# Scales of the late FFN weight units copied across partitions by TensorE, in a Mamba-2 block with a quantized FFN on eight cores

**Profile.** The page is one execution under the profiler, slowest core; times in us unless marked ns, Lnnn a source line. Parts: engine busy times, 40 slices in busy tenths (PEclk is TensorE's granted clock), DMA queues, the critical chain, the costliest instruction groups (busy, mean ns, idle before and its releaser), DMA issues.

```text
span 520.0 us, 8544 instructions; the slowest of 8 cores (507.2 to 520.0 us)
## 1 busy us (share of the span) xinstructions
PE 435.0 (84%) x2880; PEld 243.2 (47%) x2880; DVE 400.1 (77%) x614; ACT 379.3 (73%) x607; POOL 377.0 (72%) x244
## 2 busy tenths in 40 slices
PE   0688897999999989999999999999998873052685
PEld 0534444455555545554555555455555432051563
DVE  3576686899998999999897879788888664465762
ACT  5373895989997997899899889898978851234330
POOL 5392582898899699969979986997787893433330
PEclk9988998999999999999999999999999986566998
DMA  8633382358336443934564452554242305998800
GB/s 200 195 103 89 115 229 75 122 151 270 115 130 223 143 163 99 294 98 161 157 175 129 137 181 86 177 185 164 87 160 83 109 14 154 286 301 297 264 3 21
DMA packets 25591, 79.90 MB, mean 154 GB/s; under 512 B 5246, under 2 KB 6056, under 8 KB 25548
## 3 DMA queue, kind: packets, MB, share of 16 engines
q1 hardware_dynamic: 25548, 79.35, 49.2%
HBM read 78.79 MB, written 0.54 MB: 153 GB/s over the span
## 4 chain that ended last, share of the span: by engine, by line
PE 46%; DVE 14%; ACT 10%; DMA 10%; POOL 10%; issue 8%; SPq 1%; POOLq 0%; ACTq 0%; DVEq 0%
PE bank L388 14%; PE bank L389 13%; PE bank L390 13%; POOL wr L1421 5%; DMA sst<-sgu 3%; PE bank L493 3%; DVE wst L1196 3%; DMA wst<-w_in 3%; DVE hid L1044 3%; DMA sst<-sdn 2%; POOL mh L1428 1%; ACT wr L740 1%; ACT hid L765 1%; DVE hid L1233 1%; ACT yhl L857 1%
## 5 line engine op out<-in xcount | busy, mean ns | idle before, releaser
L1421 POOL TENSOR_TENSOR wr<-wst,wr 128x1024 bf16<-128x1024 f32 x104 | 224.3, 2173 | 33.7 <-ACT wr L740 33.7
L1044 DVE SCALAR_TENSOR_TENSOR hid<-bank,cparam,hid 128x511 f32<-128x511 f32 (+2 forms) x192 | 143.0, 746 | 29.8 <-ACT hid L765 25.1
L388 PE MATMUL bank<-hT,wr 128*128 128x512 bf16 (+1 forms) x320 | 117.1, 370 | 6.4 <-DVE hid L1044 3.8
L389 PE MATMUL bank<-hT,wr 128*128 128x512 bf16 (+1 forms) x320 | 116.9, 369 | 0.0
L390 PE MATMUL bank<-hT,wr 128*128 128x512 bf16 (+1 forms) x320 | 116.6, 368 | 0.0
L740 ACT ACTIVATE wr<-wst 128x1024 bf16<-128x1024 f32 x104 | 108.8, 1055 | 6.4 <-DMA wst<-w_in 6.4
L1437 POOL TENSOR_TENSOR x<-x2f,x 128x512 bf16<-128x512 f32 x48 | 55.5, 1158 | 40.5 <-ACT x L838 40.5
L765 ACT ACTIVATE hid<-bank,cparam 128x512 f32<-128x512 f32 x64 | 49.7, 776 | 24.0 <-PE bank L390 23.4
L388 PEld LDWEIGHTS bank<-hT,wr 128*128 128x128 bf16 x320 | 31.7, 99 | 40.4 <-DVE hid L1044 6.5
L390 PEld LDWEIGHTS bank<-hT,wr 128*128 128x128 bf16 x320 | 31.7, 99 | 35.2 <-issue 2.2
L389 PEld LDWEIGHTS bank<-hT,wr 128*128 128x128 bf16 x320 | 31.7, 99 | 31.4 <-issue 1.8
(11 more groups left out here) (256 smaller groups left out, 945.0 us busy)
## 6 DMA issues: line engine op xcount, KB each, us to landing
wst<-w_in SPq DMA_DIRECT2D x72, 512.0 KB, 4.1
wst<-w_out SPq DMA_DIRECT2D x32, 512.0 KB, 3.3
sst<-sgu SPq DMA_DIRECT2D x14, 512.0 KB, 8.5
wst<-wgu SPq DMA_DIRECT2D x10, 512.0 KB, 8.5
wst<-wdn SPq DMA_DIRECT2D x7, 512.0 KB, 7.3
sst<-sdn SPq DMA_DIRECT2D x7, 512.0 KB, 6.5
fst<-wgu SPq DMA_DIRECT2D x4, 512.0 KB, 6.8
hid<-x SPq DMA_DIRECT2D x4, 256.0 KB, 4.3
```

Source lines behind the costliest of these rows:

```text
L388: pe.matmul(out_ap, a_hi, b_hi, start=first, stop=False)
L389: pe.matmul(out_ap, a_hi, b_lo, start=False, stop=False)
L1044: dve.scalar_tensor_tensor(out=o, in0=src, scalar=cparam[:, g, i, 3 - d:4 - d], in1=o, op0=ALU.mult, op1=ALU.add).then_inc(S["dve_tap"] if ...
L1421: pool.tensor_tensor(wr[:, 1, n % RS, :], wst[:, RAW_AT["unit", n] % RW, :], wr[:, 0, n % RS, :], ALU.subtract).then_inc(S["pool_Wl"], 1)
```

**Starting point.**

- three runs: 518.1, 519.12, 585.18 us
- the profiled execution: 521.72 us, span of its slowest core 520.0 us
- spans of the cores: 507.2 to 520.0 us
- busy, share of the span: PE 84%, DVE 77%, ACT 73%, POOL 72%
- 440 to 450 us: PE 0.00 of 10 us busy, DVE 4.70, ACT 2.11, POOL 4.84, DMA share 0.97
- 460 to 470 us: PE 7.40 of 10 us busy, granted clock 0.78
- first layer norm done; low part of x1: 433.66 us; 435.49 us, 0.69 us long

**Reference program.**

```python
def dequantize(imatrix, scales, zeros, group_size, out_dtype):
    rs = jnp.repeat(scales, group_size, axis=0)
    rz = jnp.repeat(zeros, group_size, axis=0)
    return ((imatrix - rz) * rs).astype(out_dtype)      # groups of 128 rows, int32 weights

def ffn(x):                                             # x [.., 512], inner width 1792
    gate = silu(x @ dequantize(gate_w, gate_s, gate_z))
    up = x @ dequantize(up_w, up_s, up_z)
    return (gate * up) @ dequantize(down_w, down_s, down_z)

x = layernorm(x + mamba2(x))        # norm, projection, causal conv, chunked state, gated norm, out
x = layernorm(x + ffn(x))
```

**Change tried.** Units 0 to 3 are prepared where they were; their scales now land in the place of the unit's own split weights. The scales of all units are split into three bfloat16 parts, stored, and loaded as 63 rows (`scales`). For each of units 4 to 20 and each half of 512 columns, TensorE multiplies a 63 x 128 matrix, which has ones in the three rows of that unit, with those rows, so that the scale stands on all partitions of a PSUM bank; VectorE multiplies the integers from there, half by half. There are two such banks at a time. Eleven units have three raw buffers of their own, and ten stay on the ring of five, so that units 4 to 11 can be loaded without a wait for another FFN unit. Eight of the 17 late low parts are on VectorE, where there were five. All 17 late units are prepared behind the first norm and ahead of the first FFN product. The order of the last periods is written out; the order of the work in them stays.

```diff
+ON_RING = [7, 8, 9, 10, 11, 15, 16, 17, 18, 19]
-LO_ON_DVE = [f < NE or f in (8, 11, 14, 17, 20) for f in range(NFU)]
+LO_ON_DVE = [f < NE or f in (6, 8, 10, 12, 14, 16, 18, 20) for f in range(NFU)]
+BESIDE = [f for f in range(NFU) if f not in ON_RING]
+WITH_SUMS = list(range(11, NFU))
...
+    def scale_bank(f, half):
+
+        return (bB if half else bL[1]) if f in WITH_SUMS else bP[half]
...
             def load_ffn(f):
...
-                sem = ld_f if f < NE else ld_w[RAW_AT["ffn", f] % RW]
-                sp.dma_start(raw_unit(f).bitcast(I32), src[row, :, :]).then_inc(sem, 16)
-                if f >= RSC:
-                    sp.wait_ge(S["dve_dq"], f - RSC + 1)
-                sp.dma_start(sst[:, f % RSC, :], sc[row:row + 1, :].broadcast_to([P, U])).then_inc(ld_sc[f % RSC], 16)
+                sp.dma_start(raw_unit(f).bitcast(I32), src[row, :, :]).then_inc(raw_loaded(f)[0], 16)
+                if f < NE:
+                    sp.dma_start(early_scale(f), sc[row:row + 1, :].broadcast_to([P, U])).then_inc(ld_sc[f % 2], 16)
...
-                    if (kind, b) == ("p", 0) and 0 <= a - 1 < NE:
+                    if (kind, b) == ("p", 0) and 0 <= a - 1 < ON_RING[0]:
                         load_ffn(a - 1)
...
+            def scale_rows(f):
+
+                for half in range(2):
+                    n = 2 * (f - NE) + half
+                    if f == NE:
+                        pe.wait_ge(S["ld_sp"], 16 * 3)
+                        pe.wait_ge(S["act_pick"], 3)
+                        pe.wait_ge(S["dve_conv"], NC * G)
+                        pe.wait_ge(S["act_gate"], 2 * G)
+                    elif f == WITH_SUMS[0]:
+                        pe.wait_ge(S["dve_yg"], 2 * G)
+                        pe.wait_ge(S["dve_acc"], G)
+                    else:
+                        pe.wait_ge(S["dve_dqh"], n - 1)
+                    pe.matmul(scale_bank(f, half)[:, :], pick_unit[:, unit_row(f), :], scales[:, half * HALF:(half + 1) * HALF],
+                              start=True, stop=True).then_inc(S["pe_sc"], 1)
...
+            x1_transposed()
+            x1_sums()
+            scale_rows(4)
...
+            scale_rows(20)
             gate_up(0)
             gate_up(1)
...
+            x1_hi()
             group_sums_hi(0, bT_[1][0:NR, 0:P])
-            prepare(next(places))
...
+            ffn_hi(4)
...
+            ffn_hi(20)
             silu_hidden(0)
...
             def scaled(f):
...
-                dve.wait_ge(ld_sc[f % RSC], 16 * (f // RSC + 1))
-                dve.tensor_tensor(raw_unit(f), raw_unit(f).bitcast(I32), sst[:, f % RSC, :], ALU.mult).then_inc(S["dve_dq"], 1)
+                    for half in range(2):
+                        dve.wait_ge(S["pe_sc"], 2 * (f - NE) + half + 1)
+                        us = slice(half * HALF, (half + 1) * HALF)
+                        dve.tensor_tensor(raw[:, us], raw[:, us].bitcast(I32), scale_bank(f, half)[:, :], ALU.mult
+                                          ).then_inc(S["dve_dqh"], 1)
...
+            x1_normed()
+            x1_lo()
             group_sums_lo(0, bT_[1])
-            late()
...
+            scaled(4)
+            scaled(5)
+            scaled(6)
+            ffn_lo(6)
+            scaled(7)
+            scaled(8)
+            ffn_lo(8)
...
+            scaled(19)
+            scaled(20)
+            ffn_lo(20)
+            hidden(0)
+            hidden_lo(0)
...
             ln_rstd("dve_ln1", 3, "pool_r1")
-            prepare(sum(FFN_LATE))
+            ffn_lo(4)
+            ffn_lo(5)
+            ffn_lo(7)
+            ffn_lo(9)
...
+            ffn_lo(19)
             ln_rstd("dve_fin", 4, "pool_r2")
```

More of the change, by code:

```diff
@@ L64 @@
 RW = 5
-RSC = 3
+RF = 3
 RS = 8
@@ L188, in program @@
     yout = sb("yout", [P, D])
+    scales = yout[0:NS, :].bitcast(BF16)
     xt = hid[:, 1, 0:KD, :]
@@ L370, in _ @@
                         load_exponents(a + 1)
-                    if (kind, b) == ("p", 0) and 0 <= a - 1 < NE:
+                    if (kind, b) == ("p", 0) and 0 <= a - 1 < ON_RING[0]:
                         load_ffn(a - 1)
[L373 to L379, removed]
+            load_ffn(7)
+            load_ffn(8)
+            load_ffn(9)
+            load_ffn(10)
+            load_ffn(11)
+            load_zero_terms()
+            load_ffn(12)
+            load_ffn(13)
+            load_ffn(14)
+            load_ffn(15)
+            load_ffn(16)
+            load_ffn(17)
+            load_ffn(18)
+            load_ffn(19)
+            load_ffn(20)
             sp.wait_ge(S["dve_out"], 1)
@@ new lines, in x1_transposed, with ffn_ready, group_rows @@
+            def x1_transposed():
+                pe.wait_ge(S["dve_x1"], 1)
+                for k in range(KD):
+                    mm = pe.transpose(bT_[0][:, k * P:(k + 1) * P], acc[:, k * P:(k + 1) * P], ident[:, :])
+                mm.then_inc(S["pe_x1T"], 1)
+            def ffn_ready(f):
+                sem, value = lo_done(f)
+                pe.wait_ge(S["act_Fh"], f + 1)
+                pe.wait_ge(S[sem], value)
+            def group_rows(g):
+                return pick[:, NF - 1 - g:NF - 1 - g + NR]
@@ new lines, in gate_up @@
+            def gate_up(d):
+                if d == 0:
+                    pe.wait_ge(S["dve_dqh"], 2 * (WITH_SUMS[0] - NE))
+                if d >= 2:
+                    pe.wait_ge(S["act_sg"], d - 1)
+                    pe.wait_ge(S["dve_hv"], d - 1)
+                for f in range(2):
+                    i = FFN_UNITS.index(("gu", d, f))
+                    ffn_ready(i)
+                    w = ffn_slots[i][0]
+                    for u in range(2):
+                        o = bP[d % 2][:, (2 * f + u) * P:(2 * f + u + 1) * P]
+                        for k in range(KD):
+                            ws = slice((u * KD + k) * P, (u * KD + k + 1) * P)
+                            ks = slice(k * P, (k + 1) * P)
+                            three(o, w[:, 0, ws], w[:, 1, ws], x1T[:, 0, ks], x1T[:, 1, ks], first=(k == 0), last=False)
+                        if d == f == u == 0:
+                            pe.wait_ge(S["act_xg"], 1)
+                            pe.wait_ge(S["dve_xg"], 1)
+                            pe.wait_ge(S["ld_zsum"], 16 * 6)
+                        cols = u * FI + (2 * d + f) * P
+                        mm = pe.matmul(o, zsg[:, cols:cols + P], xg[:, 0, :], start=False, stop=True)
+                    mm.then_inc(S["pe_gu"], 1)
@@ new lines, in down @@
+            def down(d):
+                i = FFN_UNITS.index(("dn", d, 0))
+                ffn_ready(i)
+                w = ffn_slots[i][0]
+                pe.wait_ge(S["act_hh"], d + 1)
+                pe.wait_ge(S["dve_hl"], d + 1)
+                for f in range(2):
+                    for part in range(2):
+                        mm = pe.matmul(bL[0][0:NR, 0:P], group_rows(2 * d + f), hf[:, part, d % 2, f * P:(f + 1) * P],
+                                       start=(d == f == part == 0), stop=(d == ND - 1 and f == part == 1))
+                if d == ND - 1:
+                    mm.then_inc(S["pe_xg"], 1)
+                for f in range(2):
+                    fs, ws = slice(f * P, (f + 1) * P), slice(f * D, (f + 1) * D)
+                    mm = three(bA[:, :], hf[:, 0, d % 2, fs], hf[:, 1, d % 2, fs], w[:, 0, ws], w[:, 1, ws],
+                               first=(d == 0 and f == 0), last=False)
+                if d == ND - 1:
+                    pe.wait_ge(S["act_xg"], 2)
+                    pe.wait_ge(S["dve_xg"], 2)
+                    mm = pe.matmul(bA[:, :], xg[:, 1, :], zsd, start=False, stop=True)
+                mm.then_inc(S["pe_dn"], 1)
@@ new lines, in x1_sums @@
+            def x1_sums():
+                pe.wait_ge(S["act_x1"], 1)
+                pe.wait_ge(S["dve_x1l"], 1)
+                pe.wait_ge(S["pool_pick"], 2)
+                for k in range(KD):
+                    for part in range(2):
+                        mm = pe.matmul(bT_[1][0:NR, 0:P], group_rows(k), x1T[:, part, k * P:(k + 1) * P], start=(k == part == 0),
+                                       stop=(k == KD - 1 and part == 1))
+                mm.then_inc(S["pe_xg"], 1)
+            for s in range(0, G - 1):
@@ L717, in _ @@
[L717 to L724, removed]
+            g5, g6, g7 = G - 3, G - 2, G - 1
+            item(g7, 0)
@@ new lines, in _ @@
+            y_from_state(g5, 1)
+            item(g7, 1)
+            scores(g6)
+            hid_tokens(g6, 2)
+            item(g7, 2)
+            y_channels(g5, 0)
+            item(g7, 3)
+            decay_logs(g6, 0)
+            decay_logs(g6, 1)
+            decay_logs(g6, 2)
+            decay_logs(g6, 3)
+            hid_tokens(g6, 4)
+            item(g7, 4)
+            hid_tokens(g6, 5)
+            y_channels(g5, 1)
+            item(g7, 5)
+            project_out(g5, 0)
+            hid_tokens(g6, 6)
@@ new lines, in _ @@
+            project_out(g5, 1)
+            states(g6, 0)
```

(379 more changed lines are left out.)

301 lines of the change are left out of this document (160 added, 141 removed).

**Estimate beforehand.** Prediction: behind the first norm, VectorE's preparation and then TensorE's products run in series. TensorE's release at 481 + products 30.2 + clock 2.2 + waits 1.8 + end 7.45 = 522.6; forecast 522.5 us, range 515 to 530.

**Outcome.** Slower: a run takes 1.6% more time than it did.

The changed kernel takes 527.97 us (median of 4 runs, 525.8 to 528.82), the kernel before 519.68 us (median of 4 runs beside them). The ratio is 1.0163, 95% interval 1.0117 to 1.021: slower by 1.6%, some 8.5 us; whether by more than 2% stays just open. One of the four runs of the kernel before, 585.18 us, was in a slow state that hits whole executions, and the ratio leaves it out (the other three have a median of 519.12 us). The profiled execution took 527.66 us; its slowest core, core 6, has a span of 525.6 us.

The account below looks back on a forecast made before the run.

Parts of the forecast that it names:

- within 2%: Whole kernel: time differs from the kernel before by at most 2%; chance 0.78, against 0.06 faster and 0.16 slower.
- scaling was to start near 438 us: Behind the first norm: x1's low part ends at about 436.1 us, group sums of about 1.8 us follow, then scaling.
- the preparation: Behind the first norm: VectorE scales all units but the last before any FFN product; 42.7 us, releasing TensorE at about 481.
- the products and the end: After TensorE's release: products 30.2 us, half clock 2.2, waits for hidden parts 1.8, last down step to end 7.45.
- The transfers: Behind the first norm: late copies of scales (512 KB a unit) paced weight preparation; the change takes them off that path.
- the multiplies of 16 units: VectorE's preparation: each half from PSUM 0.76 us including refill of two banks, 32 x 0.76 = 24.3 us.
- seven low parts: VectorE's preparation: each waits 1.12 us behind a fresh copy and works up to 1.95 us; 7 x 2.6, given as 18.4.
- A step of a gate and up pair and a down product: TensorE's products: 2.9 us a pair and 1.65 a down step; 7 x 2.9 + 6 x 1.65 = 30.2 us.
- The half clock: TensorE's products: a granted clock of 0.50 before them costs about 2.2 us more.
- two waits for hidden parts: Among the FFN products: two waits for the hidden parts cost about 1.8 us.
- the one on the main stage: Ahead of the norm: some 3 us of ScalarE and 2 of VectorE are added, counted as 0.5 us.
- The strongest way to the other side: Preparation: refills hide fully and GpSimd leaves low parts undisturbed; 38.5 us in place of 42.7, time 518.5 us, no slower.

**Why the prediction was right, and which of its steps were off.**

**The outcome.** 522.5 us was predicted, with 515 to 530 as the range and "within 2%" as the likeliest; 527.97 us was measured, a ratio of 1.0163. The range held it and the direction was right. The point estimate was 5.5 us short. On the slowest core scaling was to start near 438 us and started at 443.27, 5.3 us late; the preparation took 42.9 us for 42.7, and the products and the end 39.4 for 41.6. So the span came out as 525.6 us for a sum of 522.6 (which rounds up by 0.3 on its way), and the products, priced too high, hid a part of the late start, which is luck. Some 2 us more are a slip of kind: the sum ends with the span of a core, and the measured time is longer than the slowest span, by 1.7 us in the profiled execution before the change (521.72 and 520.0) and by 2.1 after it (527.66 and 525.6).

**The main cause.** The changed kernel is slower because the stage behind the first norm takes 87.4 us in the mean of the cores, where it took 82.4. VectorE now prepares all late weight units before TensorE makes the first FFN product; that takes 42.9 us, and the products and the end take 39.4 us behind it, one after the other. In the preparation VectorE stands still in each beat of two units, 1.12 us for ScalarE's high part and some 0.6 us for GpSimd. Two runs, each with the same work in another order, show that both count. With the first two gate and up products and one down product placed between the preparations, the stage was 80.5 us and the kernel took 521.27 us, as long as before the change (ratio 1.0005). With VectorE's low parts one unit later in its order, so that it hardly waits for ScalarE or GpSimd any more, the stage was 73.8 us and the kernel took 514.23 us, faster than before the change (ratio 0.986), though the preparation still stood ahead of the products. So it is the series together with a preparation that stalls; the series alone did not make the kernel slower. What no run parts from this is a third difference: VectorE makes eight of the late low parts, where it made five. Each took 2.84 us with its wait, so three of them may be worth up to 8.5 us, if GpSimd can take them over without delay: an estimate, and as much as the whole difference.

**The transfers.** The prediction said that the copies of scales paced the old stage and would leave the path. That held in kind: the kernel before without its late copies took 512.01 us, with 6.1 us less behind the norm, and in the changed kernel no multiply waits for a transfer. The changed kernel is 11.1 us longer behind the norm than that one. The new order and the new division of the low parts gave back the 6.1 us and some 5 more.

**The preparation.** Predicted were 42.7 us, as 24.3 for the multiplies of 16 units and 18.4 for seven low parts (7 x 2.6 is 18.2); measured were 42.9. The terms were both off and cancelled, which is luck again. In the beat of 5.57 us the multiplies of two units take 2.72 us (456.50 to 459.22), so about 8 x 2.72 = 21.8 for 16 units: the refill of the banks showed as 0.17 us once in two units. The low part with its wait takes 2.84 (459.22 to 462.06), the first one 3.5, so about 20.5: each of them fell beside a subtraction of GpSimd and took 1.8 to 2.4 us. Alone it took 1.22. The remaining 0.6 us is the last scale product.

**The products and the end.** Predicted were 41.6 us, measured 39.4. A step of a gate and up pair and a down product took 4.44 us (VectorE's multiplies for the hidden part start at 494.53 and 498.97) for the 4.55 assumed. The half clock cost some 1.8 us for 2.2: TensorE made its first 3.8 us of products at it, with 1.39 us for what took 0.73 from 490 us on. One of the two waits for hidden parts didn't arise, since the first one had been made when the second pair ended.

**The step that failed** is the one on the main stage, the part of the kernel ahead of the norm: "some 3 us of ScalarE and 2 of VectorE, which I count as 0.5". The 0.5 isn't even in the sum. Splitting the scales into three parts took 4.2 us of VectorE (238.63 to 242.85 us), not 2, and it stood ahead of a convolution for which TensorE then waited 1.96 us. The period in which it stands (the time from one group's mean square on VectorE to the next) grew from 44.6 to 48.8 us on every core, and 3.0 us in the mean were left after the next one; the first norm came 3.1 us later in the mean. On the slowest core of each kernel it came at 438.38 us for 433.11: 3.8 of these 5.3 us are this split, and 1.5 arose in a late period that took 36.6 to 38.1 us before the change and 37.0 to 38.2 after it, by core. With the split moved two periods later the period was 44.6 us again and the mean span of the cores over all runs was 518.7 us for 521.3. The casts of 168 columns show why the price was missed: the first took 2.17 us, the last two 0.25 each. By its short rows the split would take 1.4 us (three casts of 0.25 and two subtractions of 0.33, an estimate); beside a busy GpSimd it took three times that.

**The strongest way to the other side** was a preparation in which the refills of the banks hide fully and GpSimd doesn't disturb the low parts: 38.5 us, and a time of 518.5. In the changed kernel neither came true. The run with the low parts one unit later brought the second about; there it was worth 0.57 us for each low part, besides the waits of 1.12 us.

What stays open is a part of the differences ahead of the norm. The six kernels differ little up to the second of these mean squares, and yet the mean time of that point over the cores lies between 188.1 and 191.1 us, with 2.1 us between the changed kernel and the one with the split moved, which are the same up to there; so some 2 us of any one profile's norm have no cause in the differences of the programs. The kernel without late copies had its norm 2.4 us earlier than the kernel before, and it had this lead at the second mean square already (2.6 us).

**What to carry to other kernels.**

When a change takes transfers off the path, count what now stands in one line: here the new order gave back the 6.1 us that the transfers had cost and some 5 more, and letting the first products start before the last preparation took 6.9 us off again. An engine that needs another's result right after handing over its input should take up one more unit first; here this alone was worth 13.6 us of 87.4. Price a small operation on VectorE by a row from the stage where it will stand, with GpSimd as busy as there, and look for what waits behind it.

**What the runs showed of the hardware that was not expected.**

In these runs VectorE and GpSimd held each other up when both read two operands from SBUF, the memory of the tiles, and not when VectorE read one of them from PSUM. The rows of the changed kernel, GpSimd on core 6:

```profile
453.37 2.12 POOL L1910 TENSOR_TENSOR hid<-wst,hid 128x1024 bf16<-128x1024 f32 x1 [3.44 <-ACT hid L1092]
458.94 2.12 POOL L1910 TENSOR_TENSOR gate<-wst,gate 128x1024 bf16<-128x1024 f32 x1 [3.44 <-ACT gate L1092]
```

VectorE's low part starts at 454.79 us and ends at 456.58, 1.09 us after GpSimd's subtraction has ended at 455.49; the whole of it takes 1.22 us when alone. So it did next to nothing until GpSimd had finished. The multiplies with a bank took 0.68 us each (34 of them: 0.683 in the mean from the three own buffers and 0.678 from the ring). In the run with the low parts one unit later two of them, at 458.80 us on core 1, lay beside GpSimd's subtraction of 458.89 to 461.02 and took 1.28 us together as elsewhere. This agrees with the Trainium skill, SBUF — State Buffer, section "SBUF: two separate sides", by which the two engines share one pair of ports as an exclusive lock, taken by a VectorE operation with two SBUF inputs against a GpSimd operation that reads SBUF, and the loser waits for the whole instruction. The first cast of the scales, which has one SBUF input, took 2.17 us for 0.25. It ended at 240.80 us, 0.11 us after GpSimd's subtractions beside it, on core 5:

```profile
235.49 5.20 POOL L1829 TENSOR_TENSOR wr<-wst,wr 128x1024 bf16<-128x1024 f32 x2
```

The same section names VectorE's two-port modes as the other case, and whether this cast ran in one no run here shows.

TensorE's granted clock stayed at 0.50, the lower of its two levels (1.2 GHz), from 440 to 490 us. From 443 to 486 us it made scale products of 0.60 us there, which start 0.6 to 4.1 us apart, and from 486 us on it made the products without a gap; from 490 us on the clock was 0.99. With some of the products in the gaps it was 0.83 and 0.68 in the two windows from 460 to 480 us.
